# Cross attention of three layers: who reads the sums, where the closing steps stand, and one set of token statistics for two layers

**Profile.** The page is one execution under the profiler, slowest core; times in us unless marked ns, Lnnn a source line. Parts: engine busy times, 40 slices in busy tenths (PEclk is TensorE's granted clock), DMA queues, the critical chain, the costliest instruction groups (busy, mean ns, idle before and its releaser), DMA issues. The chain is left out here.

```text
span 5137.9 us, 164634 instructions
## 1 busy us (share of the span) xinstructions
PE 4291.9 (84%) x66734; PEld 2532.0 (49%) x66734; DVE 3840.2 (75%) x7190; ACT 3057.5 (60%) x6807; POOL 1918.8 (37%) x2298
## 2 busy tenths in 40 slices
PE   4769999999975758999999987687864999999997
PEld 3535555555533524555555543366542555555553
DVE  3878888888834867888988874343346888888985
ACT  1526777777742525777777773243432777777774
POOL 2233333333202226565655620000005565565650
PEclk6569999999986568999999998698976999999998
DMA  1224444444300213444444420255003344444431
GB/s 43 62 53 104 105 100 102 102 106 106 74 6 21 62 34 90 97 103 89 100 95 97 100 48 6 68 171 150 1 1 85 87 100 94 96 101 88 100 86 30
DMA packets 377238, 406.35 MB, mean 79 GB/s; under 512 B 111260, under 2 KB 293916, under 8 KB 376232
## 3 DMA queue, kind: packets, MB, share of 16 engines
q1 hardware_dynamic: 376488, 395.82, 33.6%
HBM read 131.28 MB, written 2.25 MB: 26 GB/s over the span
## 5 line engine op out<-in xcount | busy, mean ns | idle before, releaser
L1338 DVE TRANSPOSE_TENSOR_REDUCE cross_block_max<-cross_psum 128x25 f32<-128x800 f32 x2304 | 2268.5, 1005 | 397.2 <-PE cross_psum L1146 357.4
L1278 ACT ACTIVATE cross_prob<-cross_psum 128x400 f32<-128x400 f32 x4608 | 2065.4, 501 | 456.2 <-PE cross_psum L1190 285.4
L1202 PE MATMUL cross_psum<-cross_prob,cross_v_and_ones 128*32 128x200 f32 x18432 | 1278.7, 348 | 79.0 <-DVEq L552 68.1
L1146 PE MATMUL cross_psum<-cross_q_packed,cross_k_packed 64*128 64x100 bf16 x18432 | 828.0, 209 | 126.0 <-DVE cross_block_max L1338 116.8
L1146 PEld LDWEIGHTS cross_psum<-cross_q_packed,cross_k_packed 64*128 64x128 bf16 x18432 | 479.4, 95 | 918.1 <-DVE cross_block_max L1338 481.6
L1190 PE MATMUL cross_psum<-cross_q_packed,cross_k_packed 64*128 64x100 bf16 x18432 | 821.1, 206 | 53.1 <-ACT cross_prob L1278 33.8
L1092 POOL CAST cross_k_part<-cross_k_rest 128x512 bf16<-128x512 f32 x288 | 177.0, 615 | 1251.6 <-ACT cross_k_rest L1251 1251.6
L1190 PEld LDWEIGHTS cross_psum<-cross_q_packed,cross_k_packed 64*128 64x128 bf16 x18432 | 545.6, 94 | 172.2 <-ACT cross_prob L1278 79.4
L1202 PEld LDWEIGHTS cross_psum<-cross_prob,cross_v_and_ones 128*32 128x32 f32 x18432 | 367.1, 108 | 281.3 <-DVEq L552 77.6
L1169 PE MATMUL cross_psum<-cross_ctx_channels,cross_w 128*128 128x512 f32 x576 | 342.2, 679 | 37.1 <-DMA cross_ctx_channels<-in_ctx_t 25.6
L1094 POOL TENSOR_TENSOR cross_k_rest<-cross_k_rest,cross_k_part 128x512 f32<-128x512 f32 x288 | 333.9, 1159 | 53.9 <-POOL cross_k_part L1095 36.0
(11 more groups left out here) (210 smaller groups left out, 4920.5 us busy)
## 6 DMA issues: line engine op xcount, KB each, us to landing
cross_k_packed<-cross_k_part SPq DMA_DIRECT2D x576, 384.0 KB
cross_ctx_tokens<-in_ctx_n SPq DMA_DIRECT2D x64, 704.0 KB, 4.6
attend_ctx_channels<-in_ctx_t SPq DMA_DIRECT2D x32, 722.0 KB, 8.2
cross_ctx_channels<-in_ctx_t SPq DMA_DIRECT2D x32, 704.0 KB, 5.3
attend_ctx_tokens<-in_ctx_n SPq DMA_DIRECT2D x32, 665.5 KB
cross_q_packed<-cross_q_part SPq DMA_DIRECT2D x576, 25.0 KB
self_q_packed<-self_q_part SPq DMA_DIRECT2D x96, 100.0 KB
self_k_packed<-self_k_part SPq DMA_DIRECT2D x96, 100.0 KB
```

Of the source, the lines that this page charges most:

```text
L1146: mm = pe.matmul(flat[:, o:o + TOK], kx[rn][rows, pr, k0:k0 + P], qx[rn][rows, pr, :], start=True, stop=True, tile_position=(a * SLOT, 0))
L1202: mm = pe.matmul(ps[32 * j:32 * j + 32, SUM, half_ * 2 * TOK:(half_ + 1) * 2 * TOK], v[rv][:, c0:c0 + 32], prob[:, k % PROBS, :, j * TOK:( ...
L1278: act.activation(prob[:, k % PROBS, a, :], ps[:, bank_of("S", u, a, r), 0:GT], ACT.Exp, scale=ISQ).then_inc(prob_ready, 1)
L1338: dve.tensor_reduce(bmax[:, u, :], flat[:, base:base + 2 * GT].rearrange("p (k i) -> p k i", i=32), AX.X, ALU.max, apply_transpose=True).t ...
```

**Starting point.**

| | us |
|---|---|
| median of three runs (lowest, highest) | 5136.39 (5135.99, 5139.17) |
| the profiled execution | 5139.64 |
| its span | 5137.9 |
| busy: TensorE / VectorE / ScalarE / GpSimd | 4291.9 / 3840.2 / 3057.5 / 1918.8 |
| L1338 VectorE maxima, 128x800, x2304 | 2268.5 busy, 1005 ns each |
| L1278 ScalarE exponential, 128x400, x4608 | 2065.4 busy, 501 ns each |
| L1251 ScalarE keys out of PSUM, 128x512, x288 | 688 ns each |
| L1255 ScalarE values out of PSUM, last chunk, 128x128 (stretch 4400 to 4500 us) | 362 ns each |

**Task.**

```python
# layer 1                                   # layer 3: _ada_ln(x_kv, ...)
mu = jnp.mean(x, axis=-1, keepdims=True)    # mu, var: the same formulas
var = jnp.var(x, axis=-1, keepdims=True)    # EPS = 1e-05
(x - mu) * jax.lax.rsqrt(var + 1e-06)       # (1 + scale) * (x - mu) / sqrt(var + EPS) + bias
...
scores = jnp.einsum('bqhd,bkhd->bhqk', q, k) / jnp.sqrt(jnp.float32(dh))
attn = jax.nn.softmax(scores, axis=-1)
out = jnp.einsum('bhqk,bkhd->bqhd', attn, v).reshape(B, Lq, H)
```

**Patch.**

- ScalarE copies the 400 columns of SUM to a buffer `sums` in unit 9, and it adds the bias in two instructions of 100 columns each, in unit 16 (layer 0) or 23 (layers 1 and 3). VectorE works from the buffer and no longer adds the bias.
- VectorE's closing steps stand in units 10 to 14 in layer 0 (before: 9 to 14), in units 19 to 22 in layers 1 and 3.
- The token statistics of layer 1 go two chunks to a unit in units 6 to 11 (before: units 4 to 8), their aggregation in units 12 and 13 (before: 10 and 11).
- Means and variances of all tokens are kept in `ctx_mean_var`. Layer 3 computes none; it adds its epsilon in unit 4.

```diff
+        MV = keep("ctx_mean_var", [P, NB, CHUNKS, 2])
...
-        NFIN = 6
-        def finish_part(dve, link, o_read, bank, sel, den, b, bv, part):
-            half = bank[:, 0:NHALF * 2 * TOK].rearrange("p (u a q) -> p u a q", u=NHALF, a=2)
+        def finish_part(dve, link, raw, sel, den, part):
+            half = raw[:, :].rearrange("p (u a q) -> p u a q", u=NHALF, a=2)
...
-                dve.sem_inc(o_read, 1)
...
-            elif part == 3:
+            else:
                 link(dve.tensor_tensor(sel[:, :, :], sel[:, :, :], den[:, :, :], ALU.mult))
-            else:
-                c0 = COLS[bv][0]
-                link(dve.tensor_tensor(AT[:, :, bass.ds(b * TOK, TOK)], sel[:, :, :],
-                                       C[:, c0:c0 + NHALF].rearrange("p (u o) -> p u o", o=1).to_broadcast([P, NHALF, TOK]), ALU.add))
...
-            FINISH = {9: (0,), 10: (1,), 12: (2,), 14: (3, 4)}
-            STATS = {4: range(0, 2), 5: range(2, 4), 6: range(4, 6), 7: range(6, 8), 8: range(8, 12)}
-            AGGR = {10: range(0, 6), 11: range(6, 12)}
+            NFINISH = 5
+            FINISH = {19: (0,), 20: (1,), 21: (2,), 22: (3,)} if normed else {10: (0,), 11: (1,), 12: (2,), 14: (3,)}
+            SUMS_AT, BIAS_AT = LATE + 1, 23 if normed else 16
+            STATS = {} if measured else {6 + i: range(2 * i, 2 * i + 2) for i in range(CHUNKS // 2)}
+            AGGR = {} if measured else {12: range(0, 6), 13: range(6, 12)}
+            VAR_AT = 4 if measured else 13
...
+                            def sums_out():
+                                act.wait_ge(pv_done, at(b * NU))
+                                act.wait_ge(fin, at((b - 1) * NFINISH))
+                                act.sem_inc(passed, 1)
+                                act.activation(raw[:, :], ps[:, SUM, 0:NHALF * 2 * TOK], ACT.Copy).then_inc(sums_read, 1)
+                            def biased():
+                                act.wait_ge(fin, at(b * NFINISH))
+                                act.sem_inc(passed, 1)
+                                for h in range(NHALF):
+                                    act.activation(AT[:, h, bass.ds((b - 1) * TOK, TOK)], sel[:, h, :], ACT.Identity,
+                                                   bias=col(bv, h)).then_inc(out_ready, 1)
...
+                                if prev and u == SUMS_AT:
+                                    sums_out()
+                                if prev and u == BIAS_AT:
+                                    biased()
...
-                                        dve.wait_ge(pv_done, at(b * NU))
-                                        flink = Chain(dve, fin, b - 1, NFIN)
+                                        dve.wait_ge(sums_read, at(b))
+                                        dve.wait_ge(out_ready, at((b - 1) * NHALF))
+                                        flink = Chain(dve, fin, b - 1, NFINISH)
```

More of the change, by code:

```diff
@@ L858, in _, with cross_attend @@
                         steps(step)
-        def cross_attend(name, kv, bk, bv, nth, normed=False, eps=1e-6, modulated=False):
+        def cross_attend(name, kv, bk, bv, nth, normed=False, eps=1e-6, modulated=False, measured=False):
             NU = NHALF * CHUNKS
@@ L940, in cross_attend @@
                 mflat = nc.dram_tensor(f"{name}_shift_flat", (MROWS, HEADS * TOK), BF16, kind="Internal").ap()
+                raw = st.sb("sums", [P, NHALF * 2 * TOK])
                 sel = st.sb("own_head", [P, NHALF, TOK])
@@ L953, in cross_attend @@
                 fin, sums_read, cleared = st.sem("fin"), st.sem("sums_read"), st.sem("cleared")
+                out_ready = st.sem("out_ready")
                 v_set = st.sem("v_set")
@@ L959, in cross_attend @@
                     stats = st.sb("stats", [P, CHUNKS, 6])
-                    mv = st.sb("mean_var", [P, CHUNKS, 2])
                     ve = st.sb("var_eps", [P, CHUNKS])
@@ L1066, in normalise @@
                             pool.sem_inc(passed, 1)
-                            pool.tensor_tensor(mrstd[:, :], mv[:, :, 0], rstd[:, :], ALU.mult).then_inc(rstd_ready, 1)
+                            pool.tensor_tensor(mrstd[:, :], MV[:, t, :, 0], rstd[:, :], ALU.mult).then_inc(rstd_ready, 1)
                             pool.wait_ge(rstd_ready, at(2 * t + 2))
+                            if measured:
+                                pool.wait_ge(ctx_in, loads_before + (t + 1) * NCTX)
                             pool.sem_inc(passed, 1)
@@ L1305, in statistics @@
                                 if c == 0:
-                                    dve.wait_ge(xn_ready, at(t * 3))
                                     dve.wait_ge(stats_done, at(t * 2 * CHUNKS + CHUNKS))
                                     dve.sem_inc(passed, 1)
[L1309 to L1312, removed]
+                                dve.bn_aggr(MV[:, t, c, :], stats[:, c, :]).then_inc(stats_done, 1)
+                            if u == VAR_AT:
+                                dve.wait_ge(xn_ready, at(t * 3))
+                                if not measured:
+                                    dve.wait_ge(stats_done, at((t + 1) * 2 * CHUNKS))
+                                dve.tensor_scalar(ve[:, :], MV[:, t, :, 1], eps, None, ALU.add).then_inc(var_ready, 1)
                         def period(b, r, prev, now, nxt, prep, soon, load):
@@ L1341, in period @@
                                     if part == 0:
-                                        dve.wait_ge(pv_done, at(b * NU))
-                                        flink = Chain(dve, fin, b - 1, NFIN)
-                                    finish_part(dve, flink, sums_read, ps[:, SUM, :], sel, den, b - 1, bv, part)
-                                    assert part < 4 or flink.n == NFIN
+                                        dve.wait_ge(sums_read, at(b))
+                                        dve.wait_ge(out_ready, at((b - 1) * NHALF))
+                                        flink = Chain(dve, fin, b - 1, NFINISH)
+                                    finish_part(dve, flink, raw, sel, den, part)
+                                    assert part < 3 or flink.n == NFINISH
                                 if soon and normed:
@@ L1871, in build @@
             pre2, attend2, experts, pre3,
-            lambda: cross_attend("cross3", "kv3", "bkc3", "bvc3", 2, normed=True, eps=1e-5, modulated=True),
+            lambda: cross_attend("cross3", "kv3", "bkc3", "bvc3", 2, normed=True, eps=1e-5, modulated=True, measured=True),
             post3,
```

**After the run.** The kernel needs nearly the same time, 0.47% more.

The kernel after takes 5157.32 us (median of 5 runs, 5153.65 to 5162.75) against 5136.39 us before: a ratio of 1.0047, 95% interval 1.0034 to 1.0061. That is 21 us slower, where 93 us less was forecast. The predicted range ended at 5090 us.

A forecast was written before the change was run, and what follows sets the result against it. TensorE was taken to nearly bound the kernel, with two VectorE waits in layers 1 and 3. Gains of 67 us (layer 3), 38 (layer 1) and 3 (layer 3's start), against 15 for ScalarE, gave 93 us less: 5043 us, range 4995 to 5090.

The forecast's parts named there:

- layer 3 -67 us: Layer 3: about 2.1 us less a period over 32 periods, 67 us in all.
- layer 1 -38: Layer 1: about 1.2 us less a period over 32 periods, 38 us in all.
- start of layer 3 -3: Start of layer 3: 3 us less, as it runs without computing token statistics.
- moving the closing steps to the turning units helps both: Layers 1 and 3: closing in units where TensorE has extra work shortens both VectorE waits; no size of its own.
- The wait for the sums goes: Layers 1 and 3: TensorE's 1.2 us a period until the sums are read goes, as ScalarE copies them at once.
- The wait for the block maxima nearly vanishes in layer 3: TensorE's 1.4 us a period for maxima nearly vanishes in layer 3, VectorE falling to 27 of 34 us; shrinks little in layer 1.
- The bias is worth 1.1 us a period in every layer: All layers: moving the bias to ScalarE takes 1.1 us a period from VectorE.
- No removal of waits gives layer 0 more than 3%: Layer 0: TensorE is busy 778 of 800 us, so removing waits can give no more than 3%.
- ScalarE costs 0.15 us a period: ScalarE's added 1.2 us a period, with late evictions stopping TensorE, costs 0.15 us a period, 15 us over 96.
- The way to a slower kernel that was held the likeliest: In-order ScalarE keeps sums and banks longer than VectorE did: 1.4 us net in layer 0's periods, 5180 us; slower 0.05.
- VectorE's spared time as a gain of TensorE's period: VectorE is spared 1.1 us a period in every layer, 3.7 more in layer 3, which shortens TensorE's waits on it.
- the two listed waits: Layers 1 and 3: TensorE waits on VectorE 1.2 us a period for the sums and 1.4 us for the maxima.

**Why the prediction was wrong.**

The prediction was 5043 us: layer 3 -67 us, layer 1 -38, start of layer 3 -3, against 15 us for ScalarE. By the spans of 31 periods, one for each sequence, layer 3 gave -3.8 us, layer 1 +15.8 and layer 0 +3.1; the kernel took 5157.3 us, 21 more than before.

- **The step that failed first: "moving the closing steps to the turning units helps both".** The prediction said that the last units of a period are a good place for VectorE's division of the sums, as TensorE has extra work there. It looked only at the units where the steps went, not for what VectorE has to hand over next. Behind the last block maxima comes the reduction over the chunks, which TensorE turns in unit 1 of the next period. With the closing steps right ahead of it, TensorE waited there 1.4 us a period in layer 1 and 0.7 in layer 3, where before it did not, and in 3 of 22 periods of layer 1 its clock then fell to half. This is the main cause of the measured outcome: with the change as it is and TensorE turning the maxima in unit 2 and not 1, the kernel took 5103.2 us, 0.56% faster than before and not 0.47% slower, 53 us. The kernel before was not run with that edit. Putting the closing steps back to units 10 to 14 was no cure (5160.7 us): then TensorE waited 2.5 us a period of layer 1 for block maxima in the middle of the period, with a granted clock of 0.97 in that stretch.
- **The wait for the sums goes: right.** 1.2 us a period in layers 1 and 3 before, none after. ScalarE's copy came early enough, 1.5 us ahead of VectorE in layer 0. What replaced this wait cost more in layer 1.
- **The wait for the block maxima nearly vanishes in layer 3: right, and of little use.** In its place TensorE stands still with nothing to wait for, 23.1 us in layer 3's 900 us against 2.5 before, and all eight stretches at half clock there follow such a stop. Each stop of over 1.2 us ends 1.3 to 1.8 us after a packet of instructions has come in. This term was put at nothing, though the kernel before had 14.2 us of such stops in layer 0's 800. With the key copies cut to 4 KB they went; the kernel after took 57 us less and the kernel before 30 less (67 and 36 by the ratios to runs of the kernel before made beside each), so they cost the change 27 to 31 us more.
- **The bias is worth 1.1 us a period in every layer: mis-sized.** 1.09 us was the duration in layers 1 and 3. In layer 0 the trace of before has 0.37 us for the same instruction. And the two VectorE instructions that now read the sums from SBUF went from 0.81 to 1.49 us together (medians, kernel after, layer 0), and to 1.78 with the key copies cut; the longer ones end just after a GpSimd instruction that ran beside them. So in layer 0 VectorE got more to do, not less. With the key copies cut to 4 KB, closing layer 0 in the old way brought its period from 32.27 back to 31.55 us and the kernel from 5100.1 to 5073.0. With full copies this part was not tried; there layer 0 is only 0.1 us a period slower than before.
- **No removal of waits gives layer 0 more than 3%, as TensorE is busy 778 of its 800 us: not so.** Cutting the key copies in the kernel before took layer 0 from 32.67 to 31.55 us a period, 3.4%. TensorE at half clock counts as busy; the granted clock of the stretch was 0.99 and then 1.00.
- **ScalarE costs 0.15 us a period: about right.** In layer 3's stretch TensorE waited for ScalarE 3.3 us in 900, 0.13 us a period, and in layer 1's not at all. The way to a slower kernel that was held the likeliest, ScalarE keeping sums and banks, did not come about. The kernel was slower all the same, by VectorE's order at the end of the period, by the stops of TensorE and by VectorE's longer instructions beside GpSimd.
- **VectorE's spared time as a gain of TensorE's period.** The kept statistics take 3.7 us a period from VectorE; with them computed again in layer 3 its periods were only 0.4 us longer, and 7 us more lay at the layer's start, where 3 had been put. The prediction was right that the gain stops at TensorE's own 33 to 34 us: with both obstacles out (maxima turned in unit 2, key copies cut to 4 KB), the periods of layers 1 and 3 were 34.06 and 33.49 us and the kernel took 5021.9 us. It was wrong to take that floor as reached once the two listed waits were gone. Its start was a little off too: it counted 35.8 us a period for layer 1 from numbers of instructions, and the span gives 35.3.

Open: why VectorE comes just before GpSimd's instruction in layer 0 of some kernels and just behind it in others (this goes with 0.2 to 0.3 us a period), and which part of the closing steps' slowness in layer 1 (the pair takes 1.7 us there after, by its mean, against 0.81) adds to the late chunk maxima.

**What to carry to other kernels.**

When work is moved to later units of a pipelined period, follow what the engine must hand over at the seam to the next period, and move the taker too: one unit was worth 53 us here. A wait that is removed is not yet won: list what the freed engine meets next, its instruction supply and its clock among it. Before an operand is moved from PSUM to SBUF for VectorE, look at what GpSimd does in those units, and take each duration from the layer it is used for.

**What the runs showed of the hardware.**

- TensorE can stand still for 1.3 to 3.2 us, even inside a group of matmuls that wait for nothing. In the kernel after, 20 stops of this kind stand in the three stretches, and each ends 1.3 to 1.8 us after a 16 KB packet of instructions; around the one shown, bulk copies kept the DMA engines 77% busy. Cutting six 384 KB copies a period to 4 KB took all such stops out.
- Behind a pause of 1.55 us in each period of layer 1, key copies cut, the granted clock fell to half in 11 of 31 periods; these took 36.5 us and not 35.0. Behind a pause of 1.4 us in each period of layer 3 of the same kernel it stayed at 1.00 through the stretch of 900 us.
- A stretch at half clock counts as busy time. The period of a layer whose TensorE was 97% busy still fell by 3.4% when the stops and the half clock behind them went.
- A VectorE instruction of 128x200 fp32 out of SBUF took 0.28 to 0.33 us with no GpSimd instruction beside it and up to 1.3 us with one, and out of PSUM 0.38 to 0.43 us in all 96 cases. The addition of the bias out of SBUF took 0.37 us in the 40 cases with no GpSimd instruction beside it, and 1.09 us in the 56 others, all in layers 1 and 3; each of these ended 0.22 us after the GpSimd instruction.
